# Column sums of a quantized matrix product by matmuls with 32 columns of ones in four column quarters

### Which function is being tuned?

```python
def fake_quant(x, s, z):
    q = jnp.clip(jnp.round(x / s + z), 0.0, 255.0)
    return (q - z) * s

x = x + jnp.matmul(fake_quant(_layernorm(x), s1, z1), fake_quant(ctx, s2, z2))
w = block_dequantize_3bit(weight_q3, weight_norm).reshape(2048, 2048)
x = x + jnp.einsum('bsi,oi->bso', _layernorm(x), w) + bias
```

### Which lines change?

All eight blocks now make their column sums by 16 matmuls with 32 columns of ones; slice t writes the 32 partitions of PSUM that begin at 32 (t mod 4). So each of the four quarters of psC holds the sum of four slices, 32 times. VectorE's additions and their buffers are gone. The correction matmul contracts over 128 rows instead of 64: in each quarter 16 rows with the float16 value and 16 with its remainder. For this ScalarE writes two copies of all 128 partitions (one in float16, one in float32), and VectorE multiplies the first by a column of zeros and ones and subtracts the second. That column is summed once, near the start, from parts of an identity matrix.

```diff
-COPIES = 32
+COLS = 32
+COPIES = COLS // 2
-DVE_SUMS = range(WPREP, B * NC - 1)
...
-        shift = misc[0:2 * COPIES, 0:N // 2].bitcast(fp16)
-        colpart = misc[:, N:2 * N].bitcast(fp16).rearrange("p (j n) -> p j n", j=2)
-        coltmp = misc[:, 2 * N:4 * N].bitcast(fp16).rearrange("p (j n) -> p j n", j=4)
+        shift = misc[:, 0:N // 2].bitcast(fp16)
+        shift_f = misc[:, N:2 * N]
...
             def shift_rows(s):
                 act.wait_ge(colsum_done, s + 1)
-                act.activation(shift, psC[0:2 * COPIES, :], ACT.Copy, scale=d1c[0:2 * COPIES]).then_inc(shift_high, 1)
+                act.activation(shift, psC[:, :], ACT.Copy, scale=d1c)
+                act.activation(shift_f, psC[:, :], ACT.Copy, scale=d1c).then_inc(shift_high, 1)
...
-            def sum_ctx(s, j):
...
             def shift_low(s):
-                low = slice(COPIES, 2 * COPIES)
                 dve.wait_ge(shift_high, s + 1)
-                STT(shift[low], psC[low, :], d1c[low], shift[low], ALU.mult, ALU.subtract).then_inc(shift_ready, 1)
+                if s == 0:
+                    dve.wait_ge(low_rows_ready, 1)
+                STT(shift, shift, low_rows, shift_f, ALU.mult, ALU.subtract).then_inc(shift_ready, 1)
...
-            TS(d1c, d1, 1.0 / COPIES, None, ALU.mult).then_inc(drv_ready, 1)
+            TS(d1c, d1, -1.0 / COPIES, None, ALU.mult).then_inc(drv_ready, 1)
...
             x_scale(0)
+            dve.wait_ge(const_set, 3)
+            nc.vector.tensor_reduce(out=low_rows, in_=ident_f[:, :].rearrange("p (g k) -> p g k", k=COLS)[:, :, COPIES:COLS],
+                                    axis=AX.XY, op=ALU.add).then_inc(low_rows_ready, 1)
...
-                        if s + 1 in DVE_SUMS:
-                            sum_ctx(s + 1, j)
...
                 for t in range(4 * q0, 4 * q1):
-                    last = nc.tensor.matmul(psC[:, :], ones_h[:, :], u2[:, s % 2, t, :], start=(t == 0), stop=(t == T - 1))
+                    g = t % (P // COLS)
+                    last = nc.tensor.matmul(psC[g * COLS:(g + 1) * COLS, :], ones_h[:, 0:COLS], u2[:, s % 2, t, :],
+                                            start=(t < P // COLS), stop=(t >= T - P // COLS))
...
-            def sum_columns(s):
...
             def finish1(i, s, r):
                 pe.wait_ge(shift_ready, s + 1)
-                nc.tensor.matmul(acc[i][:, :], ones_h[0:2 * COPIES, :], shift, start=False, stop=True).then_inc(acc_ready, 1)
+                nc.tensor.matmul(acc[i][:, :], ones_h[:, :], shift, start=False, stop=True).then_inc(acc_ready, 1)
...
                 pe.wait_ge(u2_ready, 4 * (s + 1))
-                if s not in DVE_SUMS:
-                    sum_slices(s, 0, 4)
-                else:
-                    sum_columns(s)
+                if s == WPREP:
+                    pe.wait_ge(scaled_ready, 1)
+                sum_slices(s, 0, 4)
```

More of the change, by code:

```diff
@@ L134, in build @@
             drv[:, n:n + 1] for n in range(14))
-        warm = drv[:, 15:16]
+        low_rows, warm = drv[:, 14:15], drv[:, 15:16]
         bn_x = sb("bn_x", [P, 2, NC, 6], fp32)
@@ L172, in build @@
         u2_ready = sem("u2_ready")
-        col_link = sem("col_link")
-        colpart_ready = sem("colpart_ready")
+        low_rows_ready = sem("low_rows_ready")
         colsum_done = sem("colsum_done")
```

### What does the profiler show before the change?

How to read it: one execution, slowest core, us unless ns; L and a number is a source line. 1 busy time by engine, 2 the same in 40 slices (tenths; PEclk the granted TensorE clock), 3 DMA queues, 4 the chain that set the end, 5 groups by cost and what they waited for, 6 DMA issues and landing times.

```text
span 998.7 us, 12344 instructions
## 1 busy us (share of the span) xinstructions
PE 960.8 (96%) x4856; PEld 441.1 (44%) x4856; DVE 523.8 (52%) x961; ACT 236.7 (24%) x150; POOL 1.6 (0%) x10
## 2 busy tenths in 40 slices
PE   0799999999999979999999999999999999999998
PEld 0454444444444444444444444444444444444443
DVE  5877856667875889795633515235153351531111
ACT  4786662423343122221111001010010100100000
POOL 0000000000000000000000000000000000000000
PEclk9999999999999989999999999999999999999999
DMA  8999977799859642114635435254352542423210
GB/s 314 329 347 335 333 247 244 259 325 304 295 139 212 160 105 74 43 54 140 162 110 126 95 96 127 63 126 98 91 135 54 126 101 88 97 50 84 63 42 32
DMA packets 131605, 155.45 MB, mean 156 GB/s; under 512 B 76016, under 2 KB 78064, under 8 KB 127344
## 3 DMA queue, kind: packets, MB, share of 16 engines
q1 hardware_dynamic: 50352, 102.52, 33.5%
q10 hardware_dynamic: 81216, 52.43, 19.5%
HBM read 104.60 MB, written 33.55 MB: 138 GB/s over the span
## 4 chain that ended last, share of the span: by engine, by line
PE 83%; DVE 6%; DMA 4%; issue 3%; ACT 3%; SPq 1%; ACTq 0%; DVEq 0%
PE acc L1063 21%; PE acc L1064 21%; PE acc L1062 21%; PE acc L1032 15%; PE acc L1037 1%; DMA scratch<-in_L_ffn_bias 1%; ACT full L394 1%; DVE bn_x L603 1%; DMA yT<-in_ctx 1%; DVE W L751 1%; DMA W<-in_x 1%; ACT full L402 1%; PE psC L1017 1%; DMA scratch<-in_L_ffn_weight_norm 1%; DVE W L765 1%
## 5 line engine op out<-in xcount | busy, mean ns | idle before, releaser
L1062 PE MATMUL acc<-W,yT 128*128 128x512 f16 x1024 | 388.1, 379 | 0.0
L1063 PE MATMUL acc<-W,yT 128*128 128x512 f16 x1024 | 388.1, 379 | 0.0
L1064 PE MATMUL acc<-W,yT 128*128 128x512 f16 x1024 | 388.1, 379 | 0.0
L930 DVE SCALAR_TENSOR_TENSOR resid<-acc,drv,resid 128x512 f32<-128x512 f32 x64 | 48.1, 752 | 353.5 <-PE acc L1064 352.9
L1032 PE MATMUL acc<-W 128*128 128x512 f16 x1024 | 232.9, 382 | 0.2 <-issue 0.2
L1062 PEld LDWEIGHTS acc<-W,yT 128*128 128x128 f16 x1024 | 100.2, 98 | 120.7 <-issue 0.2
L1064 PEld LDWEIGHTS acc<-W,yT 128*128 128x128 f16 x1024 | 100.2, 98 | 120.8
L1063 PEld LDWEIGHTS acc<-W,yT 128*128 128x128 f16 x1024 | 100.2, 98 | 120.5
L1032 PEld LDWEIGHTS acc<-W 128*128 128x128 f16 (+1 forms) x1024 | 97.9, 98 | 119.3 <-issue 11.3
L394 ACT ACTIVATE full<-yT,par,drv 128x2048 int16<-128x2048 f32 x32 | 66.8, 2088 | 39.3 <-DVE W L637 28.8
L666 DVE SCALAR_TENSOR_TENSOR resid<-acc,drv,resid 128x512 f32<-128x512 f32 x64 | 47.5, 744 | 44.9 <-PE acc L1037 33.9
(11 more groups left out here) (122 smaller groups left out, 490.8 us busy)
## 6 DMA issues: line engine op xcount, KB each, us to landing
yT<-in_ctx ACTq DMA_DIRECT2D x26, 1024.0 KB, 7.2
resid<-in_x SPq DMA_DIRECT2D x64, 256.0 KB, 5.4
x_scratch<-resid SPq DMA_DIRECT2D x64, 256.0 KB, 4.9
resid<-x_scratch SPq DMA_DIRECT2D x64, 256.0 KB, 3.9
out<-resid SPq DMA_DIRECT2D x64, 256.0 KB, 2.3
W<-in_x SPq DMA_DIRECT2D x8, 1024.0 KB, 9.5
W<-in_x ACTq DMA_DIRECT2D x8, 1024.0 KB, 8.0
yT<-in_ctx SPq DMA_DIRECT2D x6, 1024.0 KB, 13.6
```

What stands on the lines that cost most here:

```text
L930: STT(resid[:, i], acc[i][:, :], wexp, resid[:, i], ALU.mult, ALU.add).then_inc(tile_done, 1)
L1062: nc.tensor.matmul(acc[bank][:, :], yh, wh, start=(t == 0), stop=False)
L1063: nc.tensor.matmul(acc[bank][:, :], yh, wl, start=False, stop=False)
L1064: last = nc.tensor.matmul(acc[bank][:, :], yl, wh, start=False, stop=(t == T - 1))
```

### How fast was the old version?

| | |
|---|---|
| Median of 3 runs | 1000.67 us (999.32 to 1002.37) |
| The profiled execution's own time | 1000.73 us |
| Its span | 998.7 us |
| TensorE (PE) busy | 960.8 us, 96% of the span |
| VectorE (DVE) busy | 523.8 us, 52% |
| ScalarE (ACT) busy | 236.7 us, 24% |
| Mean granted TensorE clock | 0.995 of full speed |

### What was expected?

TensorE was taken to bind from 55 to 300 us. Sums gaining 7.1 us and losing 2.6 us, with 0.2 us lost in block 0, gave 4.3 us less: 996.4 us, range 993.5 to 1000.5.

### Did it help?

Faster: a run takes 0.93% less time than it did.

| | before | changed |
|---|---|---|
| Median | 1002.00 us (998.39 to 1007.42, 14 runs) | 993.21 us (987.75 to 997.96, 14 runs) |
| Profiled execution, its span | 1000.73 us, 998.7 us | 993.68 us, 991.9 us |
| TensorE busy | 960.8 us | 947.1 us |
| VectorE busy | 523.8 us | 504.9 us |
| Mean granted TensorE clock, profiled execution | 0.995 | 0.991 |

The ratio to the kernel before is 0.9907, 95% interval 0.9882 to 0.9932: 8.8 us less by the medians, against a forecast of 4.3 us less. Timed again on another chip, the changed kernel took 995.83 us beside 1003.37 us, ratio 0.9931 (0.9912 to 0.9950).

A forecast was written before the change was run, and what follows sets the result against it.

The forecast's parts named there:

- TensorE sets the pace from 55 to 300 us: From 55 to 300 us TensorE binds: its 48 column-sum matmuls there had 0.1 us of idle time ahead of them.
- A sum of 16 narrow matmuls takes 1.09 us, because four quarters work side by side: Every block's column sum: 0.87 us at four matmuls at a time, plus 0.216 us for filling and changing form.
- Blocks 1, 2 and 7 gain 7.1 us, blocks 3 to 6 lose 2.6 us: Column sums on TensorE: three blocks gain 2.37 us each, four blocks lose 0.65 us each.
- VectorE's additions, taken away, bring nothing, as nobody waited for them: Blocks 3 to 6: the additions taken off VectorE were not waited for; only how long sums hold TensorE counts.
- The 4.5 us that the forecast took from the sums: Column sums of blocks 1 to 7: 7.1 us gained less 2.6 us lost.
- Block 0 gives nothing: Block 0's first correction matmul waits for VectorE's queue, not the sums; the new reduction may add 0.2 us.
- The longer path to the correction row is hidden: One more ScalarE copy, at most 0.92 us, is hidden: the shift ended at about 158.7, first needed at 164.1.

### Why was the prediction wrong?

- **TensorE sets the pace from 55 to 300 us: right for the kernel before.** From its first correction to the second product it waited 0.42 us in 274.63. Of the time that the change freed on TensorE about half moved the end; the new waits below are what the rest ran into.
- **A sum of 16 narrow matmuls takes 1.09 us, because four quarters work side by side: right.** In the trace of the changed kernel it takes 0.98 us and 0.09 us more at the correction ahead of it. Four matmuls in four quarters take 0.33 us, four in one quarter 0.97 us. The Trainium skill ("TensorE: Matmul & The Clock Gate", section "Part 3: Packing small matmuls — row/col tiling") states 2.38 times for three column tiles; the estimate from it, in proportion for four, was the same 1.09 us, and the trace agrees.
- **Blocks 1, 2 and 7 gain 7.1 us, blocks 3 to 6 lose 2.6 us: this step failed, by a term that it left out.** Blocks 3 to 6 gained: from sum to sum block 3 fell from 187.63 - 156.59 = 31.04 us to 180.97 - 150.53 = 30.44 us. The forecast priced only the sums; that the correction matmul goes from 64 to 128 rows stands in no term of it, and it put that at nothing without a reason. But with 64 rows a correction held TensorE for 0.32 us and drew the products ahead of it out to 3.56 us; with 128 rows it was 0.22 and 3.45 us. That is 0.21 us at 52 places, 10.9 us: more than twice what the sums gave (7.1 - 2.6 = 4.5 us). **This is the main cause of the outcome.** With the narrow sums kept and the correction put back to 64 rows, the kernel was only 0.35% faster than before (ratio 0.9965, 0.9940 to 0.9990); with 128 rows it was 0.93% faster (0.9907, 0.9882 to 0.9932), and 0.69% when timed again (0.9931, 0.9912 to 0.9950). With 96 rows the correction cost no more than with 128 (0.43 us for two), so the penalty is that of the 64-row form.
- **The rows that would have told it were in the trace before.** Two corrections in a row took 0.53 us and one 0.32 us, where two matmuls of 128 rows and 512 columns stand 0.216 us apart. The Trainium skill states a rule ("TensorEngine Tiling (Array Packing)", section "Tiling Modes", "Key Properties": a change of tiling mode drains the engine). By that rule both ends of a 64-row correction pay, and the trace agrees: 0.11 us ahead, 0.10 us behind. The forecast charged such a change to the new sums and didn't see that the old corrections paid it already.
- **VectorE's additions, taken away, bring nothing, as nobody waited for them: true of the trace before, wrong once TensorE is faster.** With the correction at 128 rows and the additions kept, TensorE waited 4.32 us for the last of them in block 6 and the kernel gained only 0.25% (0.9975, 0.9951 to 0.9998); without them that wait went, and it gained 0.64% (0.9936, 0.9915 to 0.9956). So the lighter load on VectorE is what let the second gain through.
- **The 4.5 us that the forecast took from the sums: freed, but not seen in the time.** The kernel with 128 rows, without the additions and with the sums as they were gained as much (0.9936) as the changed kernel on the same chip (0.9931). From the first correction to the second product their profiled executions took 266.88 and 266.80 us: what the narrow sums freed went into waits, 1.1 us more of them, and into two groups of 16 products that took 5.14 and 5.13 us at a granted clock of 0.67, where the other kernel had none above 3.6 us. So the time came out faster, as forecast, but by a term that the forecast didn't have; in that it was luck.
- **Block 0 gives nothing: right.** Its first correction started at 46.29 us instead of 46.38, with the wait on VectorE grown from 0.70 to 1.12 us. What its corrections freed behind that, a wait of 1.91 us for VectorE ahead of block 1's sum took back.
- **The longer path to the correction row is hidden: right but for block 7.** There TensorE waited 2.79 us for it. In the kernel before, that row was ready at 294.50 + 0.74 = 295.24 us and the correction started at 295.30; now the sum ahead is 2.5 us shorter and the path some 0.6 us longer by the second copy, and the wait takes back what the shorter sum gave. The 16 products behind took 292.63 - 287.49 = 5.14 us instead of 3.46 (granted clock 0.67). With the row made early that wait went, but the kernel was no faster (0.9946, 0.9926 to 0.9967): TensorE waited 6.25 us at the transposes for the load of the next packed weights instead.
- **A gain that stood beside the change.** With that load issued earlier and nothing else changed, the ratio was 0.9856 (0.9830 to 0.9882). The load didn't land sooner for it: the copy that waits for it started at 302.29 us, in the changed kernel at 298.62, and TensorE waited 1.63 us there. What went is a later wait of 4.26 us, at the transposes of the third chunk's weights, and the lower clock behind it: nine products on, that kernel was 3.05 us ahead, and the spans differ by 3.1 us. Why an earlier load leads to this is open.
- **The balance.** From the first correction to the second product the kernel before took 321.01 - 46.38 = 274.63 us and the changed one 313.37 - 46.29 = 267.08 us, 7.55 us less. 4.5 us from the sums and 10.9 us from the corrections make 15.4 us. Waits in that stretch took 6.2 us (6.6 instead of 0.4). Matmuls at the lower clock took 1.8 us more: two groups of 16 products at 4.85 and 5.14 us and one sum at 1.23, against one group of 4.97 us before. That leaves 7.4 us. Over the whole kernel the two profiled executions differ by 1000.73 - 993.68 = 7.05 us. The time, 993.21 us, lies 0.3 us below the range given (993.5 to 1000.5 us), and the gain of 8.8 us is twice the 4.3 us foreseen.

### What carries over to other kernels?

When a change alters an operand's shape, price every instruction that reads it, and price it by the distance between starts in the trace: a matmul that keeps its columns may still take another time at both of its ends, as here with 64 or 128 rows. "Nobody waits for it" holds for the pace of the trace it was read in; when the binding engine gets faster by 1 to 2 us a block, read which releaser stands next. Time freed on the binding engine is not time gained: of the 15.4 us freed here, half arrived, and either part alone (the 128 rows or the narrow sums) brought 0.25 to 0.35%. After such a change look at where the next stage begins, too: here moving one load brought more than removing the wait that the trace showed first, though not at the place where that load is waited for.

### What did the runs show of the hardware?

- A 64-row correction among matmuls of 128 rows cost 0.21 us beyond its 0.22 us, at both of its ends; one of 96 rows cost nothing extra.
- Narrow matmuls in different column quarters ran side by side even when issued four to the same quarter in a row: 1.01 us for 16, against 0.98 us when the quarters alternate, and 0.97 us for four when only one quarter was in use.
- Behind some waits TensorE ran at its lower level (0.50 of the full clock, that is 1.2 instead of 2.4 GHz) for a while. In the changed kernel, behind waits of 4.26 and 0.95 us, two matmuls stood 0.43 us apart instead of 0.216 at 353 us, and the first eight cost 1.6 us more than at the full clock. It wasn't so after every wait: behind the wait of 2.79 us in block 7 the 16 products took 5.14 us in the changed kernel and 3.45 us in the one with the load issued earlier.
